# Another order for one step of the edge attention: drop, addition, sums, transposes

## The diff under test

No operation is added or taken away. On VectorE the drop of the maximum, L1158, leaves its place between the rest of the maximum and the second half of the score (L1162) and is done for the same group at the head of the next step; the addition to `acc`, L1132, goes from before the products (L1137) to after `z` (L1142), just before the reduction of the maximum (L1145). On ScalarE the codes (L1217) are written a step earlier and after the first products, the other products (L1236) go before the copy of the transposed one-hot matrix (L1234), and the load of the bin's number goes back. On TensorE the transposes of the one-hot matrix (L1285) go behind the first two sums, and the last two sums (L1304) ahead of the row terms (L1300).

```diff
 VectorE
+                if 3 in parts:
+                    dve.wait_ge(mnew_ready, g3 + 1)
+                    wait_positive(dve, keep_ready, g3)
+                    v.scalar_tensor_tensor(out=drop[:, :], in0=mnew[s4][:, :], scalar=reset[:, bass.ds(g3, 1)], in1=mnew[s3][:, :],
+                                           op0=ALU.add, op1=ALU.subtract).then_inc(drop_ready, 1)
                 if 1 in parts:
...
-                if 4 in parts:
-                    dve.wait_ge(sum_ready, g4 + 1)
-                    dve.wait_ge(shrunk_ready, (g4 + 1) * HEADS)
-                    v.tensor_tensor(flat(flat(acc[:, bass.ds(bin4, 1), :, :], "p a b c -> p a (b c)")), flat(shrunk[:, :, :]), psum[:, 0:HEADS * H1], ALU.add).then_inc(acc_done, 1)
                 if 3 in parts:
                     dve.wait_ge(ex_ready, g3 + 1)
...
                     v.tensor_tensor(z[:, :, :], ers[:, :, :], got[s1][:, :, D:FW], ALU.add).then_inc(z_ready, 1)
+                if 4 in parts:
+                    dve.wait_ge(sum_ready, g4 + 1)
+                    dve.wait_ge(shrunk_ready, (g4 + 1) * HEADS)
+                    v.tensor_tensor(flat(flat(acc[:, bass.ds(bin4, 1), :, :], "p a b c -> p a (b c)")), flat(shrunk[:, :, :]), psum[:, 0:HEADS * H1], ALU.add).then_inc(acc_done, 1)
                 if 2 in parts:
                     dve.wait_ge(max_ready, g2 + 1)
...
-                    wait_positive(dve, keep_ready, g2)
-                    v.scalar_tensor_tensor(out=drop[:, :], in0=mnew[s3][:, :], scalar=reset[:, bass.ds(g2, 1)], in1=mnew[s2][:, :],
-                                           op0=ALU.add, op1=ALU.subtract).then_inc(drop_ready, 1)
 ScalarE
                     nc.scalar.activation(ex[:, :, :], below[:, :, :], ACT.Exp).then_inc(ex_ready, 1)
-                if 1 in parts:
-                    act.wait_ge(coded, 2 * chunks_of(t - 1))
-                    wait_positive(act, spread_turned, t - 4)
-                    nc.scalar.activation(spread[s1][:, :, SCORES:ROWS], bcast(flat(codes[:, bass.ds((t - 1) * K, K), :]), [[0, HEADS], [1, K * CODE]]),
+                    wait_positive(act, sum_ready, g - 1)
+                    act.wait_ge(ex_ready, g + 1)
+                    act.wait_ge(got_s[s3], ((i + 1) if u == 3 else i) * 16 * K)
+                    products(ON_DVE)
+                if 0 in parts:
+                    act.wait_ge(coded, 2 * chunks_of(t))
+                    wait_positive(act, spread_turned, t - 3)
+                    nc.scalar.activation(spread[u][:, :, SCORES:ROWS], bcast(flat(codes[:, bass.ds(t * K, K), :]), [[0, HEADS], [1, K * CODE]]),
                                          ACT.Copy).then_inc(codes_ready, 1)
...
                     nc.scalar.activation(keep[s3][:, :], drop[:, :], ACT.Exp).then_inc(keep_ready, 1)
+                    bin3 = bin_of(act, g)
+                    for k in range(ON_DVE + 1, K):
+                        products(k)
                 if 0 in parts:
                     act.wait_ge(turned, t + 1)
                     wait_positive(act, me_ready, t - 3)
                     nc.scalar.activation(flat(ohT[u][:, :, :]), pT[:, 0:K * P], ACT.Copy).then_inc(ohT_ready, 1)
-                if 3 in parts:
-                    for k in range(ON_DVE + 1, K):
-                        products(k)
 TensorE
                 if 0 in parts:
-                    pe.wait_ge(oh_ready, t + 1)
-                    wait_positive(pe, ohT_ready, t)
-                    for k in range(K):
-                        ins = nc.tensor.transpose(pT[:, k * P:(k + 1) * P], oh_halves[u][:, k, :], c["identb"][:, :])
-                    ins.then_inc(turned, 1)
+                    bin0 = bin_of(pe, t)
                 if 3 in parts:
...
                     sums(g, range(ON_DVE))
                 if 0 in parts:
-                    bin0 = bin_of(pe, t)
+                    pe.wait_ge(oh_ready, t + 1)
+                    wait_positive(pe, ohT_ready, t)
+                    for k in range(K):
+                        ins = nc.tensor.transpose(pT[:, k * P:(k + 1) * P], oh_halves[u][:, k, :], c["identb"][:, :])
+                    ins.then_inc(turned, 1)
+                if 3 in parts:
+                    sums(t - 3, range(ON_DVE, K)).then_inc(sum_ready, 1)
...
                     ins.then_inc(er_ready, 1)
-                if 3 in parts:
-                    sums(t - 3, range(ON_DVE, K)).then_inc(sum_ready, 1)
```

More of the change, by code:

```diff
@@ L1208, in step @@
                     g = t - 3
-                    bin3 = bin_of(act, g)
                     act.wait_ge(below_ready, g + 1)
@@ L1220, in step @@
                     g = t - 3
-                    wait_positive(act, sum_ready, g - 1)
                     nc.scalar.activation(f[(u - 3) % 2][:, :, :, HD], below[:, :, :], ACT.Exp).then_inc(col_ready, 1)
-                    act.wait_ge(ex_ready, g + 1)
-                    act.wait_ge(got_s[s3], ((i + 1) if u == 3 else i) * 16 * K)
-                    products(ON_DVE)
-                if 3 in parts:
-                    g = t - 3
                     act.wait_ge(drop_ready, g + 1)
```

## The computation

```python
el = jnp.sum(feat_src_e * attn_l[edge_type], axis=-1)
er = jnp.sum(feat_dst_e * attn_r[edge_type], axis=-1)
e = jax.nn.leaky_relu(el + er, negative_slope=0.2)
m = jax.ops.segment_max(e, edge_dst, num_segments=N_NODES)
ex = jnp.exp(e - m[edge_dst])
denom = jax.ops.segment_sum(ex, edge_dst, num_segments=N_NODES)
alpha = ex / denom[edge_dst]
h = jax.ops.segment_sum(alpha[..., None] * feat_src_e, edge_dst, num_segments=N_NODES)
```

## Baseline

| what | value |
|---|---|
| median of 3 runs | 3354.6 us |
| profiled execution: its own time, span | 3357.77 us, 3356.0 us |
| busy over the span: PE, DVE, ACT, POOL | 81%, 63%, 44%, 60% |
| attention, 1000 to 1200 us, 200 us: PE, DVE, ACT, POOL busy | 155.59, 171.98, 155.06, 144.43 us |
| granted TensorE clock there | 0.89 of full speed |
| one undisturbed step, from one `below` (L1166) at 1101.61 us to the next at 1107.58 us | 5.97 us |
| `below` waits for PE in 900 to 1400 us | 27.8 us, 77 times, longest 1.4 |
| the gathers wait for ACT in 900 to 1400 us | 17.4 us, 12 times |

### Profiler output for the unedited kernel

One profiled execution on the slowest core, in us unless ns is written; L12 is line 12 of the kernel. 1 busy time (PEld: TensorE's weight loads), 2 busy tenths in 40 slices (PEclk: granted clock), 3 DMA queues, 4 the chain that ended last, 5 costly groups with the idle time before them and its releaser, 6 DMA issues. The chain is left out here.

```text
span 3356.0 us, 66177 instructions
## 1 busy us (share of the span) xinstructions
PE 2725.1 (81%) x16430; PEld 2042.7 (61%) x16431; DVE 2123.9 (63%) x5077; ACT 1485.8 (44%) x4487; POOL 2013.6 (60%) x1967
## 2 busy tenths in 40 slices
PE   5499893677777777774489489999999986599998
PEld 1288641454555555553455278888888855598987
DVE  8733573788888888886333578888888836511111
ACT  1223494677777777774133333333333323022222
POOL 3677687677776777777577566666666600144443
PEclk7699997689998989987599799999999995799999
DMA  4444300233333333374100242322232311366562
GB/s 127 134 134 141 105 9 20 75 84 85 86 86 82 86 83 86 85 79 41 25 10 9 63 155 85 87 87 86 86 86 86 85 16 48 115 174 174 138 189 65
DMA packets 199222, 293.35 MB, mean 87 GB/s; under 512 B 57520, under 2 KB 144805, under 8 KB 198502
## 3 DMA queue, kind: packets, MB, share of 16 engines
q0 software_dynamic: 89024, 167.58, 22.6%
q1 hardware_dynamic: 110118, 124.87, 11.7%
HBM read 227.30 MB, written 66.95 MB: 88 GB/s over the span
## 5 line engine op out<-in xcount | busy, mean ns | idle before, releaser
L1041 POOL DMA_INDIRECT att_got<-feat,att_recs x588 | 585.7, 996 | 240.8 <-issue 183.8
L1647 POOL DMA_INDIRECT conv_got<-xtab,conv_rowidx x500 | 485.1, 970 | 276.5 <-DVE conv_msg L1762 158.6
L304 POOL DMA_INDIRECT table<-recs_rec,recs_addr x367 | 395.2, 1077 | 163.0 <-issue 113.2
L1278 PE MATMUL att_psum<-att_f,att_onehot 128*128 128x260 f32 x1176 | 405.5, 477 | 79.0 <-DVE att_f L1137 79.0
L1702 PE MATMUL conv_pf<-conv_wf,conv_act 128*128 128x256 f32 x2000 | 454.1, 380 | 0.0
L1702 PEld LDWEIGHTS conv_pf<-conv_wf,conv_act 128*128 128x128 f32 x2000 | 380.7, 190 | 65.1 <-issue 0.5
L1668 ACT ACTIVATE conv_act<-conv_p,conv_bf 128x512 f32<-128x512 f32 x250 | 158.4, 684 | 497.1 <-PE conv_p L1694 497.1
L1145 DVE TENSOR_REDUCE att_tmax<-att_pmax 128x4 f32<-128x2048 f32 x147 | 335.6, 2283 | 3.4 <-PE att_pmax L1326 3.4
L304 POOL DMA_INDIRECT table<-l0a_rec,l0a_addr x237 | 240.6, 1015 | 135.4 <-issue 75.2
L1278 PEld LDWEIGHTS att_psum<-att_f,att_onehot 128*128 128x128 f32 x1176 | 242.7, 228 | 129.9 <-issue 61.0
L1204 ACT ACTIVATE att_f<-att_got,att_ex 128x64 f32<-128x64 f32 x1176 | 308.7, 335 | 0.0
(11 more groups left out here) (400 smaller groups left out, 4963.8 us busy)
## 6 DMA issues: line engine op xcount, KB each, us to landing
rt_w<-in_L_ffn_w SPq DMA_DIRECT2D x96, 512.0 KB, 4.0
feat<-l0a_feat_out SPq DMA_DIRECT2D x30, 1040.0 KB
att_got<-feat,att_recs POOLq DMA_INDIRECT x588
conv_got<-xtab,conv_rowidx POOLq DMA_INDIRECT x500, 2.8
xtab<-ln_row SPq DMA_DIRECT2D x60, 128.0 KB, 1.7
table<-recs_rec,recs_addr POOLq DMA_INDIRECT x469, 2.1
table<-l0a_empty SPq DMA_DIRECT2D x50, 120.0 KB
conv_recs<-table SPq DMA_DIRECT2D x1, 5568.0 KB, 18.1
```

What stands on the lines that cost most here:

```text
L304: self.nc.gpsimd.indirect_dma_start(out=self.table, out_offset=bass.IndirectOffsetOnAxis(ap=self.addrs[:, j:j + 1], axis=0), in_=self.recs ...
L1041: nc.gpsimd.indirect_dma_start(out=got[u][:, k, :], out_offset=None, in_=feat, in_offset=bass.IndirectOffsetOnAxis(ap=words[:, (g * K + k ...
L1278: ins = nc.tensor.matmul(psum[:, 0:HEADS * H1], oh[s3][:, k, :], flat(f[(u - 3) % 2][:, k, :, :]), start=(k == 0), stop=(k == K - 1))
L1647: nc.gpsimd.indirect_dma_start(out=got[g % 3][:, k, :], out_offset=None, in_=xtab, in_offset=bass.IndirectOffsetOnAxis(ap=rowidx[:, g * K ...
```

## On the chip

The edit cost 3.0% of the run time.

The changed kernel takes 3455.39 us (median of 8 runs, 3450.49 to 3457.73), the kernel before 3352.99 us beside it: a ratio of 1.0302, 95% interval 1.0291 to 1.0313. It is slower by 102 us.

What follows compares the result with a forecast made beforehand. VectorE sets the pace, TensorE a close second. TensorE's row delays the maximum's matmuls by 0.23 + 0.39 - 0.30 = 0.32 us at most, rather 0.2; about 120 full-clock steps make 24 us: 3378 us, between 3345 and 3412 8 times in 10.

Steps and rivals of the forecast that it cites:

- the 24 us: Attention loop: the maximum's matmuls and `below` start about 0.2 us later in about 120 full-clock steps, together 24 us.
- The row on TensorE: TensorE's step: sums start 0.23 us later, transposes add up to 0.39, slack takes 0.30; 0.32 us at most, rather 0.2.
- The low clock: Steps at granted clock 0.50: TensorE busy 5.31 of 6 us, no idle time to fill or open; no difference expected.
- The rivals among the parts: Rival causes named for the experiments, after the prediction: the addition's place and ScalarE's new order; no chances given.
- The addition's place: Experiments' rival on VectorE: the addition's move is the cause; putting it back ahead of the products gives 3350 to 3375 us.
- ScalarE's new order: Experiments' rival: one-hot copy behind the products makes scores late; transposes back at TensorE's head give 3400 to 3430 us.
- The way to the other side: Row terms and sums pack tighter, slack holds, slow-clock steps shorten by 0.7 us each: about 3335 us.

## Looking back

### Why the prediction was wrong, and its direction right by luck

The main cause of the measured outcome: the new order leaves TensorE waiting, ahead of the first sums of each step, where the transposes used to run. Its granted clock in the loop falls from 0.88 to 0.78, and 101 of 146 steps run partly at 1.2 GHz instead of 52. Filling that wait in the changed kernel with transposes that nobody reads brought the clock to 0.94 and the time from 3455.39 to 3361.16 us. Putting the real transposes back there, and nothing else, brought it to 3374.17 us. Moving them alone, in the kernel before, cost 194 us, but a part of that is a second wait, of 0.78 us in a step for ScalarE's copy of the transposes, which the whole change doesn't have.

The prediction, 3378 us and at most 3412, said slower and it became slower; but the 24 us that made it say so didn't come, and what came it had put at nothing. The direction was luck.

- **The row on TensorE.** The prediction said that addition, sums, transposes and row terms make one longer row, so that the maximum's matmuls start 0.2 us later and every full-clock step costs as much: 24 us over 120 steps, after 0.30 us of slack, the wait of the maximum's matmuls for VectorE in the kernel before. The row is there, but nearly all of it fitted the slack. From `below` to the first sums it is 2.69 us after (1123.17 to 1125.86) and 2.63 before (1101.61 to 1104.24): the drop took up idle time ahead of the row terms' product, and the sums started 0.05 us after the addition where they had started 0.15 us after the products. From the first sums to the end of the row terms, TensorE took 2.81 us after (1125.86 to 1128.67); before, where the last sums ended this row, it took 2.64 us to their end (1104.24 to 1106.88). So the transposes, 0.39 us in their own row, added 0.17 us between sums that overlap with them. Of the 0.30 us of slack 0.14 is left (1128.67 to 1128.81). This term of the sum, 24 us, measures zero on average over the full-clock steps, 6.12 us before and after, and 0.06 us in the typical one, an estimated 3 us over the 45 steps.
- **The low clock.** This is the step that failed. The prediction took about 120 of 147 steps as full-clock steps, before and after alike, and put the others at no difference because TensorE has no idle time there. Before there were 94 such steps of 146, and after there are 45; and the low-clock stretch that it read has TensorE busy for 5.31 of 6 us, so it does wait there. It asked what the new order does at each level of the clock, and not what it does to the level. The longer wait ahead of the sums was in its own numbers: it moved 0.39 us of transposes out of a wait and kept the wait. That wait, 0.38 us in the step before, is 0.74 to 0.76 us after, and the time at 1.2 GHz went from 226 to 458 us.
- **What low clock costs.** By the steps' excess over 6.12 us, a us of low clock cost 61 / 226 = 0.27 us before and 150 / 458 = 0.33 us after. By the first rate the 232 us of additional low clock are an estimated 63 us of the 88 us. The other 25 are low-clock steps that became dearer. That the row on TensorE is no longer hidden there, with sums of about 2 us, is my reading; it fits that in the changed kernel with the transposes alone put back a us of low clock cost 0.26 us again (70 us of excess over 269 us at 1.2 GHz).
- **The rivals among the parts.** The addition's place is worth 18 us: with it alone put back the kernel took 3437.27 us. ScalarE's new order, with its copy waiting for the late transposes, carries little: with the idle transposes added, ScalarE's order is the new one and its copy still waits for the late transposes (62.9 us between 900 and 1400 us, against 95.2 in the changed kernel), and the kernel is within 12 us of the one before. Neither ScalarE's order nor the drop's move was run by itself.
- **The way to the other side.** The prediction's counter-case, tighter sums and shorter low-clock steps, didn't happen: low-clock steps became longer, 7.61 us against 7.30.

The Trainium skill, "TensorE: Matmul & The Clock Gate", section "What's actually happening", says that "the default state is throttled, and activity releases the throttle". The run with idle transposes agrees: more work, and the clock rose from 0.78 to 0.94. The Trainium skill, on the same page, section "A second HAM failure mode: psum-queue depth-cycling", tells of another kernel, in which short idle times between groups of matmuls make the clock swing between its two levels. Here the clock does the same, with waits of 0.7 us in the undisturbed steps.

What stays open: which property of TensorE's waits brings the clock down. Their sum in a full-clock step isn't enough to tell. It is 1.37 us before (0.38, 0.30 and 0.69) and 1.57 in the changed kernel (0.74, 0.14 and 0.69), but 1.82 in the changed kernel with the transposes alone put back (0.49, 0.64 and 0.69), and there the clock is 0.86 and not 0.78. So something beside the sum decides, perhaps where the waits lie; no run changed that alone. Also open are the 11.2 us behind the loop.

### What to carry to other kernels

Before moving work on TensorE, ask what filled each of its waits: work that stands in a wait may look free to move, and may be what keeps the clock at 2.4 GHz. Where a loop swings between the two levels, count the steps by granted clock before and after; equal full-clock steps and more low ones point to the clock and not to a longer order. A cheap test is to add idle matmuls in the wait: here 1,160 useless ones made the changed kernel 94 us faster, though not faster than the kernel before.

### What the runs showed of the hardware that I had not expected

The same TensorE instructions kept it busy for 737 us at a mean clock of 0.88 and for 801 us at 0.78, after a change of order that lengthened one wait per step by less than 0.4 us at full clock. And adding 1,160 matmuls to TensorE, the engine with the second most busy time in this loop, took the changed kernel's loop from 1043.5 to 955.7 us. Last, in the changed kernel with only the transposes put back TensorE waits longer in a full-clock step than in the changed kernel itself, 1.82 against 1.57 us, and still is granted the higher clock, 0.86 against 0.78.
